# A cross-attention block with its up-projection computed as seven block products (Strassen's scheme) in place of eight

## The chip, the core and the metric

The kernel runs on one core of one Trainium2 chip. Its time is that of one execution on the device, in microseconds (us), from a median of three runs. Every profile is of one such execution. The engines are TensorE (PE, with its weight loads as PEld), VectorE (DVE), ScalarE (ACT), GpSimd (POOL) and SyncE (SP, which here only issues DMAs).

## The reference

One transformer block: cross attention and a feed-forward network, with 8 batches of 1024 query rows, 64 context rows per batch, width 512, 16 heads and a hidden width of 2048, in float32.

```python
q = layer_norm(x, ln1_g, ln1_b)
probs = softmax(mask((q @ wq + bq) @ (context @ wk + bk).T * scale))     # per head
x = x + (probs @ (context @ wv + bv)) @ wo + bo
h = layer_norm(x, ln2_g, ln2_b)
out = x + gelu(h @ w1 + b1) @ w2 + b2      # w1: 512 x 2048 (up), w2: 2048 x 512 (down)
```

## The kernel before

Each f32 operand of a matmul is held as two f16 halves, a high and a low part. A product is then three matmuls (high·high, high·low, low·high) that accumulate in one PSUM bank. Every large product is written that way (`triple`, line 1135).

The 8192 query rows are cut into 16 chunks of 512. A **slot** `slot(c, par, attn, ff, batch)` does the attention of chunk `c` and the feed-forward of chunk `c - 1`, so that the two fill each other's gaps. There are 17 slots: slot 0 has no feed-forward, slot 16 no attention. Each engine has its own copy of the slot, runs its instructions strictly in the order written, and waits on semaphores for the others.

The slot is laid out along 38 positions, two for each of 19 feed-forward groups `g`. In group `g` TensorE does up-projection number `g` (12 matmuls of 512 columns into one of the two banks of `ff1_ps`, line 1362), and, three groups behind (`LAG`), down-projection number `g - 3` (12 matmuls of 512 columns into `ff2_ps`, line 1384). Between the two, ScalarE applies gelu straight from PSUM (line 753), and VectorE splits the result into its f16 halves: a `tensor_scalar` (line 1114) and `low`, a `scalar_tensor_tensor` (line 829). The pairs go to four buffers `g_pair`.

The attention steps are hung into positions by the table `PLAN` (line 59), a list that every engine reads. The letters that matter here:

- Q: query projection of tile t (PE 12 matmuls), ACT copies with a bias (L691), DVE splits it (L1044, L1046).
- S: scores of row tile t (PE 24 short matmuls, L1298), DVE takes the row maxima and subtracts them (L1059, L1061; in even slots tile 0 also adds a mask, L1054). S of tile t waits until all earlier tiles are subtracted.
- E: exp on ACT (L699). It and gelu need different function tables, so each change between them is an `ACT_TABLE_LOAD`.
- U: DVE sums a row and takes the reciprocal (L1084, L1087); POOL then multiplies (`normalise`, L560).
- Z, L: ACT takes the high half of the probabilities (L711), DVE the low half (`low`); SP transposes both by DMA (L447).
- V: probabilities times values (PE, L1318); ACT and DVE bring the result to `act_T`.
- O: output projection of row tile t (PE 12 matmuls), DVE adds the residual (L1099) and takes the statistics of layer norm 2 (L796, L798, L801); POOL turns a variance into a reciprocal deviation (`rstd_of`, L511).
- G, D: layer norm 2 applied (DVE L818), high half on ACT (L687), low half on DVE (L825), transposed by DMA into `hT` for the next slot.
- N, A, C: statistics, application and halves of layer norm 1 for the next chunk.

At the end of each feed-forward, DVE adds `ff2_ps` to the residual, four tiles (L1128). POOL adds the two bias rows `bo` and `b2` early in each slot (L555, L566), when the first scores are there. W1 and W2 are turned into f16 halves in slots 0 and 1 (`convert`, L625 and L829) and stay in SBUF.

## Time and profile before

| | |
|---|---|
| median of 3 runs | 1868.91 us (1868.83 to 1869.32) |
| profiled execution, first to last instruction | 1864.5 us |
| PE busy | 1799.3 us (97%) |
| PE weight loads busy | 819.6 us (44%) |
| DVE busy | 1247.9 us (67%) |
| ACT busy | 640.5 us (34%) |
| POOL busy | 443.8 us (24%) |
| DMA, mean | 62 GB/s |

The profiled execution is 4.4 us shorter than the median of the runs, since its span leaves out what lies before the first and after the last instruction. Busy times are sums over all stages; the stages differ much from each other, which the rows further down show. An engine that is busy 67% of the span can be busy all the time in the stretch that matters.

### The profile page before, as it was taken

What the parts mean: (1) busy time and instruction counts of PE and PEld (TensorE: products, weight loads), DVE (VectorE), ACT (ScalarE), POOL (GpSimd) and SP (SyncE); (2) the same over time, 40 slices, a digit from 0 to 9 for tenths busy, and PEclk for the clock granted to TensorE, in tenths of its full rate; (3) what the DMA queues carried; (4) which work ended last, traced back from release to release, by engine and by line L of the source; (5) the groups of instructions that cost most, each with busy time, mean ns of one, the idle gap of its engine ahead of it and who ended that gap; (6) DMA issues with size and microseconds to landing.
All of it is one profiled execution on the core that took longest, in us unless ns stands there. A gap on an engine that the chain in (4) does not pass through costs nothing.

```text
span 1864.5 us, 26584 instructions
## 1 busy us (share of the span) xinstructions
PE 1799.3 (97%) x10213; PEld 819.6 (44%) x10213; DVE 1247.9 (67%) x1930; ACT 640.5 (34%) x799; POOL 443.8 (24%) x376
## 2 busy tenths in 40 slices
PE   6678899999999999999999999999999999999999
PEld 3233344444444444444444444444444444444444
DVE  6767757667675767757676676757677576866622
ACT  5654424242232424223242422324242232424211
POOL 2523114131320314122141313203141221413200
PEclk8878999999999999999999999999999999999999
DMA  8230232314123241412323131332413133231200
GB/s 288 54 105 12 46 91 46 91 23 79 35 60 77 46 91 23 78 36 57 80 46 91 19 81 38 57 80 46 91 21 77 40 57 79 46 91 19 50 23 23
DMA packets 287738, 116.27 MB, mean 62 GB/s; under 512 B 262616, under 2 KB 264192, under 8 KB 287616
## 3 DMA queue, kind: packets, MB, share of 16 engines
q1 hardware_dynamic: 287616, 114.61, 27.4%
q8 instruction: 80, 1.31, 0.3%
q14 instruction: 42, 0.34, 0.1%
HBM read 31.22 MB, written 16.78 MB: 26 GB/s over the span
## 4 chain that ended last, share of the span: by engine, by line
PE 90%; DVE 5%; POOL 1%; ACT 1%; DMA 1%; issue 1%; SPq 0%; DVEq 0%; ACTq 0%
PE ff_ps L1141 34%; PE ff_ps L1384 34%; PE at_ps L1141 18%; PE at_ps L1298 2%; PE at_ps L1318 1%; DVE w_all L829 1%; POOL arena L560 1%; DVE arena L829 0%; DVE xhat L818 0%; DMA arena<-in_L_xattn_wk 0%; PE ff_ps L1213 0%; DVE arena L1114 0%; DVE arena L1061 0%; PE at_ps L1213 0%; DVE smax L1059 0%
## 5 line engine op out<-in xcount | busy, mean ns | idle before, releaser
L1141 PE MATMUL ff_ps<-arena,w_all 128*128 128x512 f16 x3072 | 701.8, 381 | 2.3 <-DVE arena L829 2.3
L1384 PE MATMUL ff_ps<-w_all,arena 128*128 128x512 f16 x3072 | 698.0, 379 | 0.9 <-DVE arena L829 0.9
L1141 PEld LDWEIGHTS ff_ps<-arena,w_all 128*128 128x128 f16 x3072 | 300.4, 98 | 371.7 <-issue 15.6
L1384 PEld LDWEIGHTS ff_ps<-w_all,arena 128*128 128x128 f16 x3072 | 294.4, 98 | 358.6 <-issue 6.4
L753 ACT ACTIVATE arena<-ff_ps,b1p,scales 128x512 f32<-128x512 f32 x256 | 198.5, 775 | 634.6 <-PE ff_ps L1141 634.3
L1114 DVE TENSOR_SCALAR arena<-arena,scales 128x512 f16<-128x512 f32 x256 | 150.1, 586 | 215.6 <-ACT arena L753 215.5
L829 DVE SCALAR_TENSOR_TENSOR arena<-arena,scales 128x512 f16<-128x512 f32 x256 | 239.2, 934 | 9.1
L511 POOL TENSOR_TENSOR rstd<-ve,minus_half 128x1 f32<-128x1 f32 x128 | 85.6, 669 | 561.1 <-DVE ve L801 561.1
L555 POOL TENSOR_TENSOR x_sb<-x_sb,bo_row 128x512 f32<-128x512 f32 x64 | 92.6, 1477 | 359.8 <-PE at_ps L1298 350.5
L687 ACT ACTIVATE norm_hl<-xhat 128x512 f16<-128x512 f32 x120 | 73.9, 628 | 287.6 <-DVE xhat L818 287.6
L560 POOL TENSOR_TENSOR arena<-arena,rsum 128x1024 f32<-128x1024 f32 x64 | 124.8, 1971 | 176.1 <-DVE rsum L1087 176.1
L1141 PE MATMUL at_ps<-act_T,wq_hi 128*128 128x512 f16 x496 | 150.0, 384 | 9.9 <-DMA act_T<-norm_hl 9.9
L1141 PE MATMUL at_ps<-wo_hi,act_T 128*128 128x512 f16 x512 | 156.9, 383 | 2.1 <-DVE act_T L829 2.1
L1044 DVE CAST qT<-arena 128x512 f16<-128x512 f32 x64 | 31.3, 489 | 125.8 <-ACT arena L691 125.8
L691 ACT ACTIVATE arena<-at_ps,bqp,scales 128x512 f32<-128x512 f32 x64 | 49.7, 778 | 159.5 <-PE at_ps L1141 155.9
L1141 PE MATMUL at_ps<-wo_lo,act_T 128*128 128x512 f16 x256 | 98.1, 383 | 0.0
L1141 PE MATMUL at_ps<-act_T,wq_lo 128*128 128x512 f16 x248 | 95.1, 384 | 0.0
L829 DVE SCALAR_TENSOR_TENSOR act_T<-at_ps,act_T 128x512 f16<-128x512 f32 x68 | 43.9, 685 | 65.3 <-ACT act_T L714 65.3
L566 POOL TENSOR_TENSOR arena<-arena,b_row 128x512 f32<-128x512 f32 x64 | 87.3, 1394 | 0.9 <-DVE xhat L818 0.9
L825 DVE TENSOR_TENSOR norm_hl<-xhat,norm_hl 128x512 f16<-128x512 f32 x120 | 83.2, 693 | 5.1 <-ACT norm_hl L687 3.6
L1059 DVE TENSOR_REDUCE smax<-at_ps 128x16 f32<-128x1024 f32 x54 | 64.9, 1202 | 26.9 <-PE at_ps L1298 26.9
L1099 DVE SCALAR_TENSOR_TENSOR arena<-at_ps,scales,x_sb 128x512 f32<-128x512 f32 x64 | 48.0, 749 | 49.6 <-PE at_ps L1141 44.4
(154 smaller groups left out, 1377.3 us busy)
## 6 DMA issues: line engine op xcount, KB each, us to landing
x_sb<-in_x SPq DMA_DIRECT2D x64, 256.0 KB, 2.8
out_x<-arena SPq DMA_DIRECT2D x64, 256.0 KB, 2.1
w_all<-in_L_xattn_w SPq DMA_DIRECT2D x6, 1024.0 KB, 11.6
arena<-in_L_xattn_w SPq DMA_DIRECT2D x2, 1024.0 KB, 15.8
v_sb<-v_sb SPq DMA_DIRECT2D x6, 192.0 KB, 3.0
arena<-in_ctx SPq DMA_DIRECT2D x1, 1024.0 KB, 5.2
arena<-in_L_xattn_wk SPq DMA_DIRECT2D x1, 1024.0 KB, 7.4
arena<-in_L_xattn_wq SPq DMA_DIRECT2D x1, 1024.0 KB, 7.4
```

The costliest lines, as they stand in the source:

```text
L511: nc.gpsimd.tensor_tensor(rstd[:, n:n + 1], ve[:, n:n + 1], minus_half[:, :], ALU.pow).then_inc(ln_rstd, 1)
L555: nc.gpsimd.tensor_tensor(x_sb[:, t], x_sb[:, t], bo_row[:, :], ALU.add).then_inc(xb_set, 1)
L560: nc.gpsimd.tensor_tensor(pr, pr, rsum[:, t, :].unsqueeze(2).to_broadcast([P, HEADS, SC]), ALU.mult).then_inc(p_norm, 1)
L566: nc.gpsimd.tensor_tensor(x1[1 - par][:, t], x1[1 - par][:, t], b2_row[:, :], ALU.add).then_inc(x1b_set, 1)
L687: nc.scalar.activation(norm_hl[:, t, 0], xhat[:, t % 2], ACT.Copy).then_inc(n_hi, 1)
L753: nc.scalar.activation(gelu_full[g % 2], ff1_ps[:, g % 2, :], ACT.Gelu, bias=b1p[:, g:g + 1], scale=col(C1)).then_inc(g_full, 1)
L825: nc.vector.tensor_tensor(norm_hl[:, t, 1], xhat[:, t % 2], norm_hl[:, t, 0], ALU.subtract).then_inc(n_lo, 1)
L829: nc.vector.scalar_tensor_tensor(lo, src, factor, hi, ALU.mult, ALU.subtract).then_inc(done, 1)
L1059: nc.vector.tensor_reduce(smax[:, t, :], scores, AX_X, ALU.max).then_inc(s_max, 1)
L1114: nc.vector.tensor_scalar(pair[:, 0, :], gelu_full[g % 2], col(SG), None, ALU.mult).then_inc(g_hi, 1)
L1141: last = nc.tensor.matmul(out_ap, s, m, start=(i == 0), stop=(i == n - 1))
L1384: last = nc.tensor.matmul(ff2_ps[:, t, :], pair[:, s, rows], m[:, j], start=(j == 0 and i == 0), stop=(j == NJ - 1 and i == 2))
```

## The change

The 512 hidden columns of four `j` form a stage; a slot has four stages of eight positions (`HOOKS`), 32 in all. In a stage the up-projection is a product of 2 x 2 blocks: 256 of the 512 rows of `h`, 256 of its 512 columns, and 256 of the 512 columns of that part of W1. It is done by Winograd's form of Strassen's scheme, seven block products of sums of blocks. Each is 12 matmuls of 256 columns.

- TensorE: `product(st, i)`, i = 0 to 6. Products 0, 2, 4, 5 accumulate in bank X of `ff1_ps`, products 1, 3, 6 in bank Y. Products 2, 4 and 5 wait until ACT has copied X (`part_set`), product 3 waits for DVE's sum `c11`, product 6 for `c22`, product 0 of the next stage for `even_set`, its product 1 for `c12_set`. The down-projection of the stage before (`down`, 16 times 3 matmuls of 512 columns) is placed between the products.
- ACT: per stage three copies of bank X (512 wide; the last sum of X goes straight through gelu), four gelus of 256 and two of 512 in place of four of 512, and seven DMA issues (`load_w1`).
- DVE: per stage three additions of bank Y and a copy (512 wide). The splitting of the gelu results stays.
- The second layer norm: steps G and D become G, R and M. POOL forms four sums of row and column blocks for each pair of row tiles (`row_block_sums`), ACT and DVE take the halves of three own blocks (R) and four summed blocks (M). SP transposes 2 x 1536 and 2 x 2048 columns instead of 4 x 1024.
- Weights: W1 is scaled, summed and split in slots 0 and 1 by ACT, DVE and POOL (`w1_split`, `w1_mix`, `w1_lows`), stored in DRAM as 4 pieces of 7 x 256 KB, and read back in every stage, block by block, into a ring of seven blocks.
- The additions of `ff2_ps` to the residual move from the end of a slot to after the first stage of the next; an 18th slot finishes the last down-projection. `PLAN` is set to the new positions.
- Scales are changed by powers of two for the larger sums.

```diff
-LAG = 3
-GROUPS = NJ + LAG
...
+STAGES = 4
+HOOKS = 8
+SUMS = 7
...
-    7: [("Q", 0), ("Q", 1), ("Q", 2), ("Q", 3)],
-    8: [("S", 0)], 10: [("S", 1)], 11: [("E", 0), ("E", 1)], 12: [("S", 2)],
-    13: [("U", 0), ("U", 1)], 14: [("S", 3)],
-    15: [("Z", 0), ("Z", 1), ("L", 0), ("L", 1), ("E", 2), ("E", 3)],
-    16: [("U", 2), ("U", 3)],
-    18: [("Z", 2)], 19: [("Z", 3), ("L", 2), ("L", 3)],
-    23: [("V", 0), ("V", 1)], 24: [("V", 2), ("V", 3)],
-    25: [("O", 0), ("O", 1), ("G", 0), ("O", 2), ("G", 1), ("D", 0), ("O", 3), ("G", 2), ("D", 1),
-         ("G", 3), ("D", 2), ("D", 3)],
-    27: [("N", 0), ("N", 1), ("N", 2), ("N", 3)],
-    29: [("A", 0), ("A", 1), ("C", 0), ("A", 2)], 30: [("C", 1), ("A", 3), ("C", 2)], 31: [("C", 3)],
+    3: [("Q", 0), ("Q", 1), ("Q", 2), ("Q", 3)],
+    4: [("S", 0)], 6: [("S", 1)], 7: [("E", 0), ("E", 1)], 8: [("S", 2)],
+    9: [("U", 0), ("U", 1)], 10: [("S", 3)],
+    11: [("Z", 0), ("Z", 1), ("L", 0), ("L", 1), ("E", 2), ("E", 3)],
+    12: [("U", 2), ("U", 3)],
+    14: [("Z", 2)], 15: [("Z", 3), ("L", 2), ("L", 3)],
+    19: [("V", 0), ("V", 1)], 20: [("V", 2), ("V", 3)],
+    21: [("O", 0), ("O", 1), ("G", 0), ("O", 2), ("G", 1), ("R", 0), ("O", 3), ("G", 2), ("G", 3), ("R", 1)],
+    22: [("N", 0), ("N", 1), ("N", 2), ("N", 3)],
+    23: [("M", 0)], 24: [("M", 1)],
+    25: [("A", 0), ("A", 1), ("C", 0), ("A", 2)], 26: [("C", 1), ("A", 3), ("C", 2)], 27: [("C", 3)],
...
+            def row_block_sums(c, u):
+                pool.wait_ge(ln_out, 8 * c + (TT + 2 * u + 2))
+                one, two = norm2_rows(2 * u), norm2_rows(2 * u + 1)
+                s3, s4, s2, s1 = (sums32[u][:, n * HALF:(n + 1) * HALF] for n in range(4))
+                nc.gpsimd.tensor_tensor(sums32[u][:, 0:D], one, two, ALU.subtract).then_inc(row_sums, 1)
+                nc.gpsimd.tensor_tensor(s1, two[:, 0:HALF], two[:, HALF:], ALU.add).then_inc(row_sums, 1)
+                pool.wait_ge(row_sums, 8 * c + (4 * u + 1))
+                nc.gpsimd.tensor_tensor(s4, s3, s4, ALU.add).then_inc(row_sums, 1)
+                nc.gpsimd.tensor_tensor(s2, two[:, HALF:], s3, ALU.subtract).then_inc(row_sums, 1)
...
+                for t in range(3):
                     rstd_of(c, TT + t)
-                if not isinstance(c, int) or c < NCHUNK - 1:
+                row_block_sums(c, 0)
+                rstd_of(c, TT + 3)
+                row_block_sums(c, 1)
...
+                    def reload(*which):
+                        if not last and not late:
+                            for i in which:
+                                load_w1(i, (d + 1) % N1)
+                    def part(n, into):
+                        act.wait_ge(x_ps, 4 * st + (n + 1))
+                        nc.scalar.activation(into, ff1_ps[:, 0, :], ACT.Copy).then_inc(part_set, 1)
+                    def gelu(out, src, j):
+                        return nc.scalar.activation(out, src, ACT.Gelu, bias=b1p[:, 4 * d + j:4 * d + j + 1],
+                                                    scale=col(C1))
+                    if ff:
+                        if is_slot(c, 1) and d in (1, 2):
+                            act.wait_ge(w1_stored, 16 * (d + 2))
+                        wait(act, c22_set, st)
+                        part(0, parts[0])
+                        reload(0)
+                    hook(HOOKS * d)
+                    if ff:
+                        act.wait_ge(c11_set, st + 1)
+                        for q in range(2):
+                            gelu(pre[:, q, 0, 0], pre[:, q, 0, 0], 2 * q)
+                    hook(HOOKS * d + 1)
+                    if ff:
+                        wait(act, c12_set, st)
+                        part(1, parts[1])
+                        reload(1, 2)
+                    hook(HOOKS * d + 2)
+                    hook(HOOKS * d + 3)
+                    if ff:
+                        act.wait_ge(c11_set, st + 1)
+                        part(2, parts[0])
+                        reload(3, 4)
+                    hook(HOOKS * d + 4)
+                    hook(HOOKS * d + 5)
+                    if ff:
+                        act.wait_ge(x_ps, 4 * st + 4)
+                        if not late:
+                            act.wait_ge(g_lo, 4 * st - 2)
+                        gelu(pre[:, 0, 0, 1], ff1_ps[:, 0, 0:HALF], 0)
+                        gelu(pre[:, 1, 0, 1], ff1_ps[:, 0, HALF:], 2).then_inc(even_set, 1)
+                        reload(5)
+                    hook(HOOKS * d + 6)
+                    if ff:
+                        act.wait_ge(c12_set, st + 1)
+                        gelu(pre_j[1], pre_j[1], 1)
+                        gelu(pre_j[3], pre_j[3], 3).then_inc(odd_set, 1)
+                        reload(6)
...
+                def split_gelu(st, j, order):
+                    nc.vector.tensor_scalar(g_pair[j][:, 0, :], pre_j[j], col(SG), None, ALU.mult).then_inc(g_hi, 1)
+                    dve.wait_ge(g_hi, 4 * st + (order + 1))
+                    low(g_pair[j][:, 1, :], pre_j[j], col(SG), g_pair[j][:, 0, :], g_lo)
+                y = ff1_ps[:, 1, :].rearrange("p (q n) -> p q n", q=2)
+                part0, part1 = (v.rearrange("p (q n) -> p q n", q=2) for v in parts)
+                for d in range(STAGES if attn or ff else 1):
+                    st = 4 * c + (d - 4)
+                    before = not is_slot(c, 0) and not (is_slot(c, 1) and d == 0)
+                    if before:
+                        dve.wait_ge(odd_set, st)
+                        split_gelu(st - 1, 1, 2)
+                    if ff:
+                        dve.wait_ge(y_ps, 3 * st + 1)
+                        dve.wait_ge(part_set, 3 * st + 1)
+                        if before:
+                            dve.wait_ge(g_lo, 4 * st - 2)
+                        nc.vector.tensor_tensor(pre[:, :, 0, 0], y, part0, ALU.add).then_inc(c11_set, 1)
+                    hook(HOOKS * d)
+                    if before:
+                        wait(dve, ff2_done, 4 * st - 4)
+                        split_gelu(st - 1, 3, 3)
+                    for h in range(1, 5):
+                        hook(HOOKS * d + h)
+                    if ff:
+                        dve.wait_ge(y_ps, 3 * st + 2)
+                        dve.wait_ge(part_set, 3 * st + 3)
+                        if before:
+                            dve.wait_ge(g_lo, 4 * st)
+                        nc.vector.tensor_tensor(pre[:, :, 1, 1], y, part0, ALU.add).then_inc(c22_set, 1)
+                    hook(HOOKS * d + 5)
+                    if ff:
+                        dve.wait_ge(y_ps, 3 * st + 3)
+                        nc.vector.tensor_tensor(pre[:, :, 1, 0], y, part1, ALU.add).then_inc(c12_set, 1)
+                    hook(HOOKS * d + 6)
+                    if ff:
+                        dve.wait_ge(even_set, st + 1)
+                        split_gelu(st, 0, 0)
+                        split_gelu(st, 2, 1)
+                    hook(HOOKS * d + 7)
+                    if d == 0 and not is_slot(c, 0) and not is_slot(c, 1):
+                        for t in range(TT):
+                            dve.wait_ge(ff2_done, 16 * c + (t + 1 - 16 - 4))
+                            if t == 0:
+                                dve.wait_ge(x1b_set, 4 * c - 4)
+                            old = x1[par][:, t]
...
+                    pe.wait_ge(w1_loaded[i], 16 * (st + 1))
+                    if i == 0 and st % STAGES == 0:
+                        for n in range(TT):
+                            pe.wait_ge(h_moved[n], 16 * c)
+                    if i == 0:
+                        wait(pe, even_set, st)
+                    elif i == 1:
+                        wait(pe, c12_set, st)
+                    elif i in X_ORDER:
+                        pe.wait_ge(part_set, 3 * st + X_ORDER[i])
+                    elif i == 3:
+                        pe.wait_ge(c11_set, st + 1)
+                    else:
+                        pe.wait_ge(c22_set, st + 1)
+                    on_x = i in X_ORDER
+                    for q in range(2):
+                        out_ap = ff1_ps[:, 0 if on_x else 1, q * HALF:(q + 1) * HALF]
+                        cols_of = slice(q * P, (q + 1) * P)
+                        n = 0
+                        for k in range(2):
+                            for s, m in ((0, 0), (0, 1), (1, 0)):
+                                last = nc.tensor.matmul(out_ap, w1_ring[:, i, k, s, cols_of], left(1 - par, i, m, k),
+                                                        start=(n == 0 and q == 0 and i in (0, 1, 3)),
+                                                        stop=(n == 5 and q == 1),
+                                                        skip_group_check=i not in (0, 1, 3))
+                                n += 1
+                    last.then_inc(x_ps if on_x else y_ps, 1)
...
+                    products(0, 1)
+                    downs(0)
+                    hook(HOOKS * d)
+                    downs(1, 2)
+                    hook(HOOKS * d + 1)
+                    products(2, 3)
+                    downs(3)
+                    hook(HOOKS * d + 2)
+                    downs(4, 5, 6)
+                    hook(HOOKS * d + 3)
+                    products(4)
+                    downs(7)
+                    hook(HOOKS * d + 4)
+                    downs(8, 9, 10)
+                    hook(HOOKS * d + 5)
+                    downs(11)
+                    products(5, 6)
+                    hook(HOOKS * d + 6)
+                    downs(12, 13, 14, 15)
+                    hook(HOOKS * d + 7)
```

## Rows read from the trace of the kernel before

**Rows 1.** The page: busy time, share of the span, and instructions of each engine.

```profile
PE 1799.3 (97%) x10213; PEld 819.6 (44%) x10213; DVE 1247.9 (67%) x1930; ACT 640.5 (34%) x799; POOL 443.8 (24%) x376
```

**Rows 2.** Busy by stretch: slots 0; 1; 2 to 15; 16; last row within a slot.

```profile
core 0: us, PE busy (x) PEld busy (x) DVE busy (x) ACT busy (x) POOL busy (x), PEclk, DMA share, GB/s
0.00:120.89 120.89, 75.34 (x470) 35.63 (x470) 87.36 (x180) 70.10 (x95) 46.05 (x44) 0.82 0.56 168
120.89:253.62 132.73, 116.50 (x624) 51.09 (x625) 100.22 (x159) 55.19 (x76) 27.90 (x24) 0.92 0.24 47
253.62:1778.05 1524.43, 1524.43 (x8738) 695.44 (x8737) 1036.78 (x1556) 502.74 (x612) 369.85 (x308) 1.00 0.27 57
1778.05:1864.50 86.45, 83.03 (x385) 37.45 (x383) 23.50 (x38) 12.45 (x16) 0.00 (x0) 0.99 0.07 24
1369.27:1396.05 26.78, 26.78 (x188) 12.73 (x185) 26.01 (x26) 13.77 (x14) 15.74 (x11) 1.00 0.09 17
```

**Rows 3.** Timeline of PE, slot 12: start us, length us, engine, line, operation, count.

```profile
1319.18 2.75 PE L1141 MATMUL ff_ps<-arena,w_all 128*128 128x512 f16 x12
1321.77 2.75 PE L1384 MATMUL ff_ps<-w_all,arena 128*128 128x512 f16 x12
...
1368.49 0.84 PE L1298 MATMUL at_ps<-arena,qT 64*128 64x128 f16 x24
1369.27 2.76 PE L1384 MATMUL ff_ps<-w_all,arena 128*128 128x512 f16 x12
```

**Rows 4.** Timeline of DVE, slot 12, scores to softmax sums, then statistics.

```profile
1373.03 1.49 DVE L1114 TENSOR_SCALAR arena<-arena,scales 128x512 f16<-128x512 f32 x1
...
1376.12 1.21 DVE L1059 TENSOR_REDUCE smax<-at_ps 128x16 f32<-128x1024 f32 x1
...
1378.50 1.56 DVE L1114 TENSOR_SCALAR arena<-arena,scales 128x512 f16<-128x512 f32 x1
...
1385.22 1.21 DVE L1084 TENSOR_REDUCE ssum<-arena 128x16 f32<-128x1024 f32 x1
...
1386.64 1.16 DVE L1084 TENSOR_REDUCE ssum<-arena 128x16 f32<-128x1024 f32 x1
...
1390.34 0.50 DVE L1114 TENSOR_SCALAR arena<-arena,scales 128x512 f16<-128x512 f32 x1
...
1391.55 2.35 DVE L829 SCALAR_TENSOR_TENSOR qT<-arena,qT 128x1024 f16<-128x1024 f32 x2
...
1434.82 0.69 DVE L796 BATCH_NORM_STATS2 stats<-x_sb 128x6 f32<-128x512 f32 x1
...
1439.03 0.49 DVE L1114 TENSOR_SCALAR arena<-arena,scales 128x512 f16<-128x512 f32 x1
```

**Rows 5.** Timeline of ACT, slot 12: the exp of tiles 2 and 3.

```profile
1392.96 2.19 ACT L699 ACTIVATE arena<-arena,scales 128x1024 f32<-128x1024 f32 x2
```

**Rows 6.** Groups by line and form: busy us, mean ns, idle before.

```profile
L1128 DVE SCALAR_TENSOR_TENSOR arena<-ff_ps,scales,arena 128x512 f32<-128x512 f32 x64 | 43.6, 744 | 54.5 <-PE ff_ps L1384 54.5
L818 DVE TENSOR_SCALAR xhat<-arena,mv,rstd 128x512 f32<-128x512 f32 x64 | 34.9, 545 | 2.1 <-POOL rstd L511 0.3
L687 ACT ACTIVATE norm_hl<-xhat 128x512 f16<-128x512 f32 x120 | 73.9, 628 | 287.6 <-DVE xhat L818 287.6
L714 ACT ACTIVATE act_T<-at_ps 128x512 f16<-128x512 f32 x64 | 34.7, 594 | 46.1 <-PE at_ps L1318 45.7
L578 POOL TENSOR_TENSOR w_all<-arena,w_all 128x512 f16<-128x512 f32 x4 | 5.5, 1376 | 17.4 <-ACT arena L669 17.2
```

**Rows 7.** Timeline of PE in slot 1, after a wait for a transpose.

```profile
209.34 1.48 PE L1318 MATMUL at_ps<-arena 64*32 64x512 f16 x24 [5.46 <-DMA arena<-qT]
210.75 4.82 PE L1141 MATMUL ff_ps<-arena,w_all 128*128 128x512 f16 x12
```

**Rows 8.** The queue of SP: one DMA issue; then DMA issues by kind.

```profile
1433.16 0.41 SPq L452 DMA_DIRECT2D x_sb<-in_x  x1
...
w_all<-in_L_xattn_w SPq DMA_DIRECT2D x6, 1024.0 KB, 11.6
```

More of the change, by code:

```diff
@@ L774, in _ @@
+            slots(act, slot)
         @block.vector
@@ L1122, in slot @@
[L1122 to L1131 removed]
+                    aside(c, position)
@@ L1133, in _ @@
+            slots(dve, slot)
         @block.tensor
@@ new lines, in slot, with products, downs @@
+                for d in range(STAGES if attn or ff else 1):
+                    st = 4 * c + (d - 4)
+                    def products(*which):
+                        if ff:
+                            for i in which:
+                                product(st, i)
+                    def downs(*which):
+                        if c > 0 and st > 0:
+                            for n in which:
+                                down(st - 1, n)
+                    products(0, 1)
[17 more added lines that the diff above has]
+                    downs(12, 13, 14, 15)
+                    hook(HOOKS * d + 7)
```

574 lines of the change are left out of this document (337 added, 237 removed), and 4 rows, old and new, of the table PLAN_FIRST.

## The prediction

> **What bounds the kernel now.** The page's first part says TensorE is busy 97% [rows 1]; the busy table by stretch says where the rest is. Slots 2 to 15 last 1524.43 us and PE is busy for all of it, at a granted clock of 1.00, so 108.89 us a slot with no wait at all. The gaps lie in slot 0 (75.34 of 120.89 us) and slot 1 (116.50 of 132.73) [rows 2]. So a change of PE's work shows one for one in 14 slots, as long as no new wait appears. The timeline gives PE's pace: twelve matmuls of 512 columns every 2.59 us (1321.77 - 1319.18), 215.8 ns each; 24 score matmuls take 0.78 us [rows 3].
>
> The cover for a new wait is what DVE leaves. Its 67% hides a stretch of 26.78 us, from the first scores to the softmax sums, in which it is busy for 26.01 us [rows 1, 2]. Nothing waits there now because the feed-forward runs three groups ahead and gives buffers to both sides. The change takes just this distance away, as its waits show.
>
> **What PE saves.** 512 columns at 2.4 GHz (granted clock 1.00) are 213.3 ns, so 2.5 of the 215.8 ns come on top. A matmul of 256 columns costs 107.9 ns if the 2.5 halve and 109.2 if they stay; I take 109.2. A stage was 48 x 215.8 = 10.36 us and becomes 84 x 109.2 = 9.17. The gain is 1.19 us a stage, 4.74 a slot, and a slot without waits would be 104.15 us. A product is 1.31 us, a down step (3 matmuls) 0.65, its group of four 2.59. A weight load (819.6 us / 10213 = 80 ns [rows 1]) still fits under 109.
>
> *TensorE: Matmul & The Clock Gate* of the Trainium skill, section "Back-to-back issue gap", gives 131 ns for sustained matmuls of 512 columns and 81 for 128. By a line through these, 256 columns would cost 98 ns, and the seven products (8.2 us) more than the eight (6.3). The trace has 215.8 ns where that table has 131, and agrees with the same section's N/2.4 + 2.5, so I leave the table out.
>
> **What DVE and ACT get.** Estimates from the nearest rows: DVE: 12 additions per slot, one PSUM and one SBUF source. The nearest row is the residual sum, 0.744 us, with a pitch near 0.7 [rows 6]: +8.6 us. R and M (2 x (512 + 256) and 2 x 1024 columns for 4 x 512) add about 2. That is 1036.78 / 14 = 74 us before [rows 2] and 85 after, of some 104. ACT: 12 copies at 0.594 us [rows 6], half gelus and R, M: +11 us; 28 DMA issues at 0.41 [rows 8]: +11.5, on 36 us. POOL: about 7 us. No engine is full over the slot. What counts is the order inside a stage. I walk the three places where a product waits for a long list.
>
> *Place A, from product 6 of stage 0 to product 5 of stage 1.* PE's own work between them: three score steps at 0.78 = 2.34, products 0 to 4 at 1.31 = 6.55, sixteen down steps at 0.648 = 10.36: 19.3 us. Product 5 waits for ACT's third copy, which stands behind position 11 (Z, Z, E, E). The chain on DVE and ACT is: c12 0.7 and 0.2 latency; maxima and subtraction of S 2.38 (1378.50 - 1376.12); two splits, one while POOL adds biases, 3.09 (1376.12 - 1373.03), one free, 1.2 (1391.55 - 1390.34) [rows 4]; four residual sums 2.7 [rows 6], which now stand here; a split 1.2; c11 0.7; S 2.38; a split 1.2; then from the first U to the last exp 9.93 us (1385.22 to 1392.96 + 2.19) [rows 4, 5]; the copy 0.6 [rows 6]. Sum 26.3, wait 7.0. If POOL takes nothing from DVE it is 5.1.
>
> *Behind it:* product 6 needs c22, which follows two more U: 0.7. In even slots S of tile 0 with its mask delays c22 of stage 0: 0.3 on the mean.
>
> *Place B, from the last output projection (O3, stage 2) to product 3 of stage 3.* PE's own work: products 5, 6, 0, 1, 2 6.55 and eight down steps 5.2: 11.7 us. DVE is held by R0, which waits for ACT behind G1 (1.0 for 768 columns in two instructions, from 0.628 for 512 [rows 6]); R0 itself 1.05 (from 1.18 for 1024 [rows 4], in two instructions); then O3 1.8 (0.75 and statistics 1.05); two G 1.1; ACT's R1 1.0; R1 1.05; c12 0.7; four N 4.2 (1439.03 - 1434.82); two splits 2.4; M0 1.2; a split 1.2; c11 0.7 [rows 4, 6]. Sum 17.4, wait 5.7. R and M are operations the trace before doesn't have; at nothing (lower bound) the wait is 1.2, and with POOL's sums on DVE's port as in the slow split (3.09 for 1.2) it is about 8.
>
> *Place C, product 4 of stage 3.* It waits for ACT's second copy, behind A2. From c11: M1 1.2, split 1.2, A, A 1.1, C0 0.7, A2 0.55, ACT 0.63, copy 0.6 = 6.0, against PE's 3.9: 2.1.
>
> Sum: 0.3 + 7.0 + 0.7 + 5.7 + 2.1 = 15.8 us of waits; the slot is 104.15 + 15.8 = 120.0.
>
> *The clock.* After a wait of 5.46 us the same 24 matmuls took 1.48 us instead of 0.84 and the next twelve 4.82 instead of 2.75 [rows 7], 2.7 us lost at the lower level. Waits of 4 to 5 us stand twice in my slot, but part of what is lost lies under DVE's chain. I take 1.5, bounds 0 and 5. **Slot: 121.5 us.**
>
> The DMAs (7 x 256 KB per stage, 70 GB/s on top of 57 [rows 2]) are issued a stage ahead; I cost them at nothing. Uncovered they delay the transposes in front of V, up to 5.5 us a slot as in slot 1 [rows 7].
>
> **Ends.** Slot 0 gets one W1 piece: ACT 4 + 7 instructions at 0.63 to 0.7, seven subtractions on POOL at 1.376 us = 9.6 [rows 6], a store of 1.8 MB and a load (11.6 us for 1 MB, queueing included [rows 8]). Part hides under the output projection. I take +14 (bounds 0, 30): 135. Slot 1 must bring three more pieces through the same chain, each about 12 of engines and 10 to 20 of store, the next split waiting for the store, and ACT waits in order: 70 to 95 us in front of its last stage, against some 73 that PE needs to get there; it has one stage of downs less (-10.4). From 132.7 I take 160 (bounds 125, 190). The last four stages have no attention, 19.53 x 4 = 78, and the downs of the last one 10.4, with the end as before 3.5.
>
> **The sum.** 135 + 160 + 14 x 121.5 (1701) + 78.1 + 10.4 + 3.5 = 2088 us of span, against 1864.5; with the 4.4 around it **2093 us** against the median of 1868.9, 12% slower.
>
> **The rivals.**
>
> 1. *PE stays the bound* (faster). One mechanism: product 5 of stage 1 and product 3 of stage 3 get their inputs within PE's own 19.3 and 11.7 us. Then 14 x 104.5 = 1463, and the total 135 + 160 + 1463 + 92 + 4.4 = 1854. It decides at waits of 1.4 us a slot together; the break-even slot is 105.5. For it: DVE has 20% free over the slot. Against it: DVE's instructions in place A alone, without any wait, up to c22, sum to 24.7 us (those above, four U at 1.4, one more S, two L at 1.18) [rows 4, 6], over PE's 20.6 there. Chance 0.07.
> 2. *The chains are shorter*: POOL takes nothing from DVE, R and M cost little, no clock loss: 1.9 + 4 + 1.5 less, 114 a slot: 1596 + 391 = 1988. Chance 0.15.
> 3. *The forecast*, 118 to 125 a slot: 2040 to 2145. Chance 0.6.
> 4. *More waits than mine*: transposes in front of V or of the next slot late beside the ring, the clock low more often, slot 1 longer. 128 a slot and up, 2185 and more. Chance 0.15.
> 5. *The change doesn't do what it says*, the ring waits on each product because ACT issues it late: seven waits a stage would make 130 and more. Each load is issued a stage (some 25 us) ahead. Chance 0.03.
>
> From 0.2% up or down (3.7 us, what a measurement here can tell from none): faster 0.07, same 0.01, slower 0.92. The range leaves out rival 1, the far half of 4 and rival 5, and takes in 2 with a shorter set-up: 1955 to 2185.
>
> **What would show it.** Right: in slots 2 to 15 PE has idle time, the largest of it before the product that follows ACT's copy in stage 1 and around the change to stage 3, released by ACT and DVE; groups of twelve 256-column matmuls with a pitch of 1.31 us; DVE without idle time from the first residual sum to c22; granted clock under 1.00 behind the waits. Wrong: a PE busy all the time with a slot near 104, or a slot whose waits lie at DMAs.

## The result and the profile after

The changed kernel takes 2144.6 us (median of four runs, 2143.0 to 2148.3) against 1868.9: a ratio of 1.148, 95% interval 1.1466 to 1.1498. The forecast was 2093 within 1955 to 2185, and 0.92 for slower. The page's first part and the busy table by stretch (us; then busy us and instructions of PE, PEld, DVE, ACT, POOL; granted clock, DMA share, GB/s), cut at the starts of slots 1, 2 and 16 as [rows 2] is:

```profile
PE 1810.2 (84%) x12501; PEld 1064.7 (50%) x12501; DVE 1385.4 (65%) x2154; ACT 814.1 (38%) x1179; POOL 597.8 (28%) x532
```

```profile
0.00:144.12 144.12, 73.18 (x454) 34.30 (x455) 94.39 (x181) 74.19 (x103) 64.99 (x59) 0.77 0.62 179
144.12:319.67 175.55, 110.97 (x720) 65.02 (x721) 120.52 (x166) 79.18 (x120) 64.55 (x53) 0.81 0.49 129
319.67:2052.04 1732.37, 1537.38 (x10753) 909.15 (x10752) 1135.61 (x1752) 639.11 (x920) 468.24 (x420) 0.96 0.49 117
2052.04:2144.20 92.16, 88.64 (x577) 56.27 (x575) 34.87 (x57) 21.62 (x36) 0.00 (x0) 1.00 0.27 85
```

No engine is near being full, as PE was in [rows 1]: PE fell from 97% to 84%. In slots 2 to 15 PE was busy for all of 1524.43 us and now idles 195.0 of 1732.4, and the granted clock there fell from 1.00 to 0.96. A slot went from 108.9 to 123.7 us. The set-up is longer too: slot 0 by 23.2 us, slot 1 by 42.8. Here are PE's waits in one steady slot (slot 10, 1311.11 to 1435.00; timeline of PE, the time idle and its releaser in brackets), where [rows 3] had none:

```profile
1338.84 1.47 PE L1649 MATMUL ff_ps<-arena,w_ring 128*128 128x256 f16 x12 [0.52 <-DVE arena L1388]
...
1348.08 0.81 PE L1671 MATMUL ff_ps<-w_all,arena 128*128 128x512 f16 x3 [1.67 <-DVE arena L1405]
...
1365.73 4.32 PE L1649 MATMUL ff_ps<-arena,w_ring 128*128 128x256 f16 x24 [4.03 <-ACT arena L946]
...
1372.48 2.78 PE L1649 MATMUL ff_ps<-arena,w_ring 128*128 128x256 f16 x24
...
1383.52 0.84 PE L1593 MATMUL at_ps<-arena 64*32 64x512 f16 x24 [1.10 <-DMA arena<-qT]
...
1408.05 2.95 PE L1649 MATMUL ff_ps<-arena,w_ring 128*128 128x256 f16 x24 [2.37 <-ACT arena L949]
...
1415.09 4.02 PE L1671 MATMUL ff_ps<-w_all,arena 128*128 128x512 f16 x9 [4.09 <-DVE arena L1055]
...
1425.25 1.47 PE L1649 MATMUL ff_ps<-arena,w_ring 128*128 128x256 f16 x12 [0.37 <-ACT arena L946]
```

They sum to 14.2 us. Two products are 24 matmuls of 256 columns: 2.78 us undisturbed, 4.32 behind the wait of 4.03. Behind the wait of 4.09, nine down matmuls take 4.02 us; at 215.8 ns each they are 1.9. Here the fall of the clock is paid on top of the wait; the section on the prediction shows slots where it isn't.

### The profile page after: what moved, and what is told of

It reads as the page before. It is cut to its first block, busy times and chain, and to the rows that moved or that the text cites. A ratio compares the mean times of both kernels' runs of the same rounds, so it can differ in the third digit from the quotient of the medians.

```text
span 2144.2 us, 33045 instructions
## 1 busy us (share of the span) xinstructions
PE 1810.2 (84%) x12501; PEld 1064.7 (50%) x12501; DVE 1385.4 (65%) x2154; ACT 814.1 (38%) x1179; POOL 597.8 (28%) x532
## 4 chain that ended last, share of the span: by engine, by line
PE 42%; DVE 19%; issue 12%; POOL 10%; DMA 6%; ACT 6%; DVEq 3%; SPq 2%; ACTq 1%; POOLq 0%
PE at_ps L1418 13%; PE ff_ps L1671 13%; PE ff_ps L1649 13%; DMA arena<-qT 4%; POOL arena L689 3%; POOL x_sb L678 3%; POOL arena L683 3%; DVEq L1020 2%; DVE arena L1358 2%; SPq L499 2%; DVE stats L1019 1%; DVE arena L1055 1%; ACT arena L866 1%; DVE xhat L1045 1%; DVE arena L1327 1%
## 5 line engine op out<-in xcount | busy, mean ns | idle before, releaser
L1649 PE MATMUL ff_ps<-arena,w_ring 128*128 128x256 f16 x5376 | 681.4, 285 | 163.8 <-ACT arena L946 83.3
L1671 PE MATMUL ff_ps<-w_all,arena 128*128 128x512 f16 x3072 | 741.5, 389 | 68.8 <-DVE arena L1055 49.0
L1649 PEld LDWEIGHTS ff_ps<-arena,w_ring 128*128 128x128 f16 x5376 | 543.5, 102 | 324.5 <-issue 197.8
L949 ACT ACTIVATE arena<-arena,b1p,scales 128x256 f32<-128x256 f32 (+1 forms) x256 | 167.0, 700 | 276.8 <-DVE arena L1376 210.4
L1055 DVE SCALAR_TENSOR_TENSOR arena<-arena,scales 128x512 f16<-128x512 f32 x260 | 209.6, 806 | 9.1
L683 POOL TENSOR_TENSOR arena<-arena,rsum 128x1024 f32<-128x1024 f32 x64 | 121.8, 1925 | 251.5 <-DVE rsum L1334 251.5
L946 ACT ACTIVATE arena<-ff_ps 128x512 f32<-128x512 f32 x192 | 112.9, 588 | 137.1 <-PE ff_ps L1649 124.5
L1392 DVE TENSOR_TENSOR arena<-ff_ps,arena 128x512 f32<-128x512 f32 x64 | 44.0, 688 | 150.0 <-PE ff_ps L1649 150.0
L949 ACT ACTIVATE arena<-ff_ps,b1p,scales 128x256 f32<-128x256 f32 x128 | 65.0, 558 | 149.9 <-PE ff_ps L1649 149.7
L878 ACT ACTIVATE qT<-arena 128x1024 f16<-128x1024 f32 x62 | 65.1, 1052 | 88.8 <-POOL arena L683 88.8
L1418 PEld LDWEIGHTS at_ps<-act_T,wq_hi 128*128 128x128 f16 x496 | 49.0, 99 | 81.4 <-issue 24.8
```

The source lines that it names most:

```text
L683: nc.gpsimd.tensor_tensor(pr, pr, rsum[:, t, :].unsqueeze(2).to_broadcast([P, HEADS, SC]), ALU.mult).then_inc(p_norm, 1)
L878: nc.scalar.activation(prob_halves(c, t)[:, 0], probs[t], ACT.Copy, scale=PROB_SCALE).then_inc(z_hi, 1)
L946: nc.scalar.activation(into, ff1_ps[:, 0, :], ACT.Copy).then_inc(part_set, 1)
L949: return nc.scalar.activation(out, src, ACT.Gelu, bias=b1p[:, 4 * d + j:4 * d + j + 1], scale=col(C1))
L1055: nc.vector.scalar_tensor_tensor(lo, src, factor, hi, ALU.mult, ALU.subtract).then_inc(done, 1)
L1418: last = nc.tensor.matmul(out_ap, s, m, start=(i == 0), stop=(i == n - 1))
```

## Experiments: the order of the list

Theory *order*: the waits exist because the product's input stands behind a list of other steps on DVE and ACT; move these steps and the waits go. Rival *conserved slack*: DVE is nearly full between two products, so a wait that is removed comes back at the next one. *Place A* and *place B* are the prediction's: the stretch up to product 5 of stage 1, and the one around the change to stage 3. Other rivals: the ring's DMA traffic, and the narrow matmuls.

**e1, the next slot's statistics behind product 3's input.** Edit in the order table `PLAN`:

```
-    22: [("N", 0), ("N", 1), ("N", 2), ("N", 3)],
-    23: [("M", 0)], 24: [("M", 1)],
-    25: [("A", 0), ("A", 1), ("C", 0), ("A", 2)], 26: [("C", 1), ("A", 3), ("C", 2)], 27: [("C", 3)],
+    23: [("M", 0)], 24: [("M", 1), ("N", 0), ("N", 1), ("N", 2), ("N", 3)],
+    26: [("A", 0), ("A", 1), ("C", 0), ("A", 2)], 27: [("C", 1), ("A", 3), ("C", 2)], 28: [("C", 3)],
```

> The four N (statistics of the next chunk) move from position 22 to 24, behind M1; A and C move one position back. Nothing is computed otherwise. Theory 'order' (the time is lost where a product or a down step waits behind a long list on DVE): the list in front of the first down step of stage 3 is 4.2 us shorter, its wait of 4.09 us and the low clock behind it (about 2 us) go, while product 6 of stage 3 may wait 1 to 2 us; slot from 123.7 to 118.5-120.5, total 2075-2100. Theory 'ring' (the reloading of W1 slows what PE needs) and theory 'narrow' (256-column matmuls are what costs): both expect no change, 2140-2148.

Measured 2119.3 us (ratio 1.135, 1.1327 to 1.1373), 25 us less. The PE timeline in stage 3:

```profile
1386.87 2.95 PE L1648 MATMUL ff_ps<-arena,w_ring 128*128 128x256 f16 x24 [2.37 <-ACT arena L948]
1390.00 2.12 PE L1670 MATMUL ff_ps<-w_all,arena 128*128 128x512 f16 x9 [0.19 <-DVE arena L1054]
1394.19 1.47 PE L1648 MATMUL ff_ps<-arena,w_ring 128*128 128x256 f16 x12 [0.77 <-DVE arena L1375]
1405.63 4.45 PE L1648 MATMUL ff_ps<-arena,w_ring 128*128 128x256 f16 x24 [2.83 <-ACT arena L945]
```

The wait of 4.09 is 0.19, and the matmuls behind it take 2.12 us again. But 0.77 and 2.83 are new. The second stands before product 5: ACT's third copy now stands behind the high halves of all four tiles (L846), whose input DVE gives only after the four statistics. The slot fell by 2.1 us, and the time less than theory *order* expected (2075 to 2100).

**e2, the exp and its sums of tiles 2 and 3 behind ACT's copy.**

```
-    11: [("Z", 0), ("Z", 1), ("L", 0), ("L", 1), ("E", 2), ("E", 3)],
-    12: [("U", 2), ("U", 3)],
+    11: [("Z", 0), ("Z", 1), ("L", 0), ("L", 1)],
+    12: [("E", 2), ("E", 3)], 13: [("U", 2), ("U", 3)],
```

> In stage 1 the exp of tiles 2 and 3 moves from position 11 to 12, behind ACT's third copy of bank X, and the sums U2, U3 from 12 to 13. Nothing is computed otherwise. Theory 'order': product 5 of stage 1 no longer waits for a table load and two exps (3.5 us), its wait of 4.03 us falls under 1 us and the 1.5 us of low clock behind it goes; the wait of V for its transposes grows by up to 1.5 us. Slot 118.5-120.5, total 2075-2100. Theories 'ring' and 'narrow': 2140-2148.

Measured 2122.2 us (1.1365, 1.1333 to 1.1398), 22 less, again short of the 2075 to 2100 expected. In PE's timeline the wait of 4.03 is 0.54; three smaller ones follow:

```profile
1346.05 2.84 PE L1649 MATMUL ff_ps<-arena,w_ring 128*128 128x256 f16 x24 [0.54 <-ACT arena L946]
1351.88 2.78 PE L1649 MATMUL ff_ps<-arena,w_ring 128*128 128x256 f16 x24 [0.40 <-ACT arena L949]
1358.21 1.47 PE L1649 MATMUL ff_ps<-arena,w_ring 128*128 128x256 f16 x12 [1.47 <-ACT arena L946]
1360.78 1.47 PE L1649 MATMUL ff_ps<-arena,w_ring 128*128 128x256 f16 x12 [1.10 <-DVE arena L1376]
```

**e3, both edits.**

> Both moves together. Theory 'order': the two waits lie in different stages, so their gains add: slot 114-117, total 2010-2055, granted clock 0.96 and more over the span (0.936 in the changed kernel). A rival within it, 'conserved slack' (DVE is the bound, a wait removed comes back at the next product): less than half of it, total above 2090.

Measured 2089.5 us (1.119, 1.1171 to 1.1209): 55 us less, so the gains add (25 + 22). It is 35 us above what theory *order* expected and at the edge of the rival's (above 2090). The busy table over twelve steady slots, after and then e3:

```profile
355.75:1842.26 1486.51, 1318.68 (x9216) 779.48 (x9216) 977.12 (x1520) 548.70 (x792) 398.11 (x360) 0.96 0.49 117
```

```profile
353.34:1791.02 1437.68, 1295.95 (x9216) 765.83 (x9216) 998.54 (x1519) 547.04 (x792) 401.61 (x360) 0.98 0.51 121
```

The slot is 119.8 us for 123.9: 2.2 us less idle, 1.9 less PE busy with the same 9216 matmuls. The order theory holds in direction, and the rival in part: the two waits were 8.1 us together, and only 2.2 of idle time went; new ones of 0.2 to 2.6 us stand elsewhere.

**e7, e3 with R (ACT's and DVE's halves of the own blocks) one position later**, `21: ... ("R", 0) ... ("R", 1)` to `22: [("R", 0), ("R", 1)]`.

> The two moves of the run before, and both steps R (the halves of the second layer norm's own blocks) from position 21 to 22, behind ACT's gelus of X. Theory 'order': product 0 of stage 3 waits for ACT, which stands in R1 behind the last layer norm; its wait of 2.37 us goes, and with it the low clock behind it (1.7 us at times). Slot 115-117.5 against 119.8, total 2030-2060. Rival 'conserved slack': DVE has R then between c12 and the splits, the next down step waits as long, total 2080-2095.

Measured 2089.7 us (1.119, 1.1149 to 1.1232), nothing gained on e3. The wait of product 0 (2.37) is gone and this one stands there instead, in PE's timeline:

```profile
1377.65 2.12 PE L1671 MATMUL ff_ps<-w_all,arena 128*128 128x512 f16 x9 [2.36 <-DVE arena L1055]
```

Here the rival is right: 2.37 us became 2.36 at the next step.

**e6, the whole table rewritten**: the queries and scores one position or two earlier, three of the four exps at position 7 and the fourth behind ACT's third copy, R at 22, the statistics at 25 and 26 and A, C at 29, late in the last stage. In slot 1 alone, the steps of the second chunk's layer norm (`PLAN_SECOND`) also stand ahead of those of `PLAN` at the same position; so it is in e9 and e12.

```
...
+    2: [("Q", 0), ("Q", 1), ("Q", 2), ("Q", 3)],
+    3: [("S", 0)], 5: [("S", 1)], 6: [("S", 2)], 7: [("E", 0), ("E", 1), ("E", 2)], 8: [("S", 3)],
+    9: [("U", 0), ("U", 1), ("U", 2)],
+    11: [("Z", 0), ("Z", 1), ("L", 0), ("L", 1)],
+    12: [("E", 3)], 13: [("U", 3)],
...
+    22: [("R", 0), ("R", 1)], 23: [("M", 0)], 24: [("M", 1)], 25: [("N", 0), ("N", 1)], 26: [("N", 2), ("N", 3)],
+    29: [("A", 0), ("A", 1), ("C", 0), ("A", 2), ("C", 1), ("A", 3), ("C", 2), ("C", 3)],
...
-            return PLAN.get(position, []) + second
+            return second + PLAN.get(position, [])
```

> Only the table of positions is written anew, all computation stays: Q 2, S 3, 5, 6, 8, E 7 (three) and 12, U 9 (three) and 13, Z and L as before without E between them, O and G 21, R 22, M 23 and 24, N 25 and 26, A and C all at 29. Each list between two products is then shorter than TensorE's own work there by the durations of the trace. Theory 'order': slot 107-112, total 1925-1995, granted clock 0.98 or more in the steady slots. By the rival 'conserved slack' the slot stays above 117 (2050 and more). Neither expects it under the kernel before: a slot of 104.15 with no wait would give 144 + 176 + 1458 + 92 = 1870, since slots 0 and 1 have grown by 66 us, as much as 14 slots save.

Measured 2036.3 us (1.0915, 1.0888 to 1.0942), 108 us less than the changed kernel and the fastest version with seven products; still 9% over the kernel before, above the 1925 to 1995 of theory *order* and below the 2050 of its rival. Twelve slots of the busy table:

```profile
352.51:1741.37 1388.86, 1278.84 (x9218) 763.81 (x9217) 1005.41 (x1520) 547.65 (x793) 401.68 (x360) 0.99 0.53 126
```

115.7 us a slot, 9.2 of it idle. A wait of 2.35 us before a down step of stage 3 stands in every slot; the rest are four to eight pieces of 0.2 to 2.8 us, spread over the products and V. DVE is busy 84 us of 116.

**e9, e6 with R at 23 and M at 24.**

> The rewritten table, with R moved once more, from 22 to 23, behind the two splits that the first down steps of stage 3 wait for, and M both at 24. Theory 'order': the wait of 2.35 us before that down step goes, and the low clock behind it; product 3 of stage 3 may wait 1 to 2 us more. Slot 112.5-114.5 against 115.7, total 1985-2020. 'Conserved slack': 2030-2045.

Measured 2043.1 us (1.092, 1.0889 to 1.0951), no gain. The 2.35 of e6 is gone, and PE's timeline has these, both before a product 3:

```profile
1473.09 1.47 PE L1648 MATMUL ff_ps<-arena,w_ring 128*128 128x256 f16 x12 [1.67 <-DVE arena L1375]
1495.87 2.72 PE L1648 MATMUL ff_ps<-arena,w_ring 128*128 128x256 f16 x12 [3.00 <-DVE arena L1375]
```

The first stands in every slot, the second, of 3.0 to 7.6 us, in five of thirteen. Four slots of thirteen take 112.6 to 113.4 us, as theory *order* has it; most of the others lose it there, before V or before the query projection, and the total is the rival's (2030 to 2045).

## Experiments: single costs

**e5, the residual sums of the down-projection 8 columns wide.**

```
-nc.vector.scalar_tensor_tensor(old, ff2_ps[:, t, :], col(C2), old, ALU.mult, ALU.add
+nc.vector.scalar_tensor_tensor(old[:, 0:8], ff2_ps[:, t, 0:8], col(C2), old[:, 0:8], ALU.mult, ALU.add
                                ).then_inc(out_set, 1)
```

> Leaves out most of the four additions of the down-projection to the residual (8 of 512 columns are added), with the rest of the changed kernel as it is: 4 x 0.5 = 2.1 us less on DVE at one place, between product 6 of stage 0 and the third copy in stage 1. Theory 'list' (place A is a sum of DVE instructions, and each microsecond of it is one of TensorE's wait): the first down step of stage 1 waits 1.5 us less or not at all, product 5 waits about 2 us less than the two together (5.7) did before, slot 121-122.5 instead of 123.8, total 2100-2125. Rival 'ACT' (product 5 waits for ACT's own queue, tables and DMA issues, whatever DVE does): product 5's wait grows by what the first one loses, total 2138-2148.

Measured 2108.1 us in one run; 121.1 us a slot, 2.8 less. DVE's work fell by 25.4 / 12 = 2.1 us a slot. The two waits behind it shrink from 1.67 and 4.03 to 1.15 and 2.46, 2.1 together, by PE's timeline; one of 0.61 is new before product 6:

```profile
1326.95 0.81 PE L1671 MATMUL ff_ps<-w_all,arena 128*128 128x512 f16 x3 [1.15 <-DVE arena L1405]
1343.03 1.47 PE L1649 MATMUL ff_ps<-arena,w_ring 128*128 128x256 f16 x12 [2.46 <-ACT arena L946]
```

Of the 2.8 us, 1.8 are idle time and 1.0 faster matmuls. One us of DVE time in this list costs about one us of the slot, or more with the clock behind it, which is the prediction's reading of place A. Rival *ACT* expected no gain (2138 to 2148) and is out.

**e4, each ring load 32 of 1024 columns.**

```
-act.dma_start(w1_ring_all[:, i * QUARTER:(i + 1) * QUARTER],
-              w1_sums[piece, :, i * QUARTER:(i + 1) * QUARTER]).then_inc(w1_loaded[i], 16)
+act.dma_start(w1_ring_all[:, i * QUARTER:i * QUARTER + 32],
+              w1_sums[piece, :, i * QUARTER:i * QUARTER + 32]).then_inc(w1_loaded[i], 16)
```

> Leaves out most of each reload of the ring: every DMA that ACT issues brings 32 of 1024 columns, in the same number and at the same place, so that W1 is wrong from the second piece on. Theory 'order': only V's wait of 1.1 us and some first waits of slot 1 go, total 2110-2140. Theory 'ring' (115 MB more on the DMA engines are what slows the kernel): most of the 19.6 us lost per slot comes back, total under 2000.

Measured 2120.3 us in one run, 24 less. The table of twelve slots:

```profile
348.89:1818.52 1469.63, 1320.34 (x9216) 781.87 (x9216) 976.73 (x1519) 549.67 (x792) 397.77 (x360) 0.96 0.31 61
```

122.5 us a slot at 61 GB/s, for 123.9 at 117: the traffic costs 1.4 us a slot, the wait before V above all (1.10 in the slot shown, gone here). By the medians, the transposes of the normalised rows land after 3.5 us for 5.1, those of the probabilities after 4.6 for 5.1, those into `hT` after 4.3 in both. Of the waits of places A and B, 4.03 and 2.37 are unchanged. The 4.09 is 2.60 in the slot I looked at, but not for the traffic: the two products before it ran slowly (4.45 us for 2.95), which four slots of the changed kernel show as well. Theory *ring* (under 2000) is out.

**e8, the kernel before with each up-projection matmul of 512 columns as two of 256**, nothing else.

```
+for q in range(2):
+    side = slice(q * HALF, (q + 1) * HALF)
+    last = triple(ff1_ps[:, g % 2, side], [((w1_hi[:, k, cut], w1_lo[:, k, cut]),
+                                            (old[:, 0, k, side], old[:, 1, k, side]))
+                                           for k in range(KT)])
+last.then_inc(ff1_done, 1)
```

> The kernel before, with one change: each up-projection matmul of 512 columns is issued as two of 256 (6144 in place of 3072), all eight products kept. It measures the price of narrow matmuls by itself. Prediction's value, 109.2 ns each: 2 x 109.2 - 215.8 = 2.6 ns per pair, x 3072 = 8 us, total 1873-1877. Theory 'narrow' (a 256-column matmul is bound by its weight load or another fixed cost): at 120 ns it would be 74 us, total 1935 and more, and the seven products' saving of 76 us would never have been there.

Measured 1876.2 us (1.0043, 1.0026 to 1.006), 8.2 us more for 16 x 4 x 48 = 3072 pairs: 2.7 ns a pair, so a matmul of 256 columns is 109.2 ns, and theory *narrow* (1935 and more) is out. The page:

```profile
PE 1809.5 (96%) x13285; PEld 1122.7 (60%) x13285; DVE 1248.5 (67%) x1930; ACT 640.5 (34%) x799; POOL 443.8 (24%) x376
```

## Experiments: the set-up

Slot 0's growth is one wait and what stands before it, by PE's timeline of the changed kernel. The same rows show slot 1's:

```profile
126.26 0.58 PE L1443 MATMUL ff_ps<-on_diagonal,ones 4*128 4x4 f32 x2 [10.04 <-DVE on_diagonal L1068]
144.12 6.77 PE L1649 MATMUL ff_ps<-arena,w_ring 128*128 128x256 f16 x48 [17.27 <-DMA arena<-arena]
171.87 1.01 PE L1418 MATMUL at_ps<-act_T,wq_hi 128*128 128x512 f16 x2 [20.99 <-DMA act_T<-norm_hl]
...
198.66 2.71 PE L1649 MATMUL ff_ps<-arena,w_ring 128*128 128x256 f16 x12 [9.10 <-DVE arena L1388]
207.96 4.66 PE L1649 MATMUL ff_ps<-arena,w_ring 128*128 128x256 f16 x24 [5.70 <-DMA w_ring<-w_sums]
...
221.01 4.94 PE L1649 MATMUL ff_ps<-arena,w_ring 128*128 128x256 f16 x24 [5.58 <-ACT arena L946]
244.62 2.72 PE L1649 MATMUL ff_ps<-arena,w_ring 128*128 128x256 f16 x12 [10.65 <-ACT arena L946]
```

In the kernel before, the last wait of slot 0 was 2.3 us, and slot 1's waits were 9.85, 5.5 and 0.9. SP's queue tells where 17.27 is from: it waits for the store of the sums, issues their loads, and only then the four transposes of the second layer norm's halves and block sums:

```profile
120.59 0.43 SPq L531 DMA_DIRECT2D w_sums<-arena  x1
128.10 3.48 SPq L581 DMA_DIRECT2D w_ring<-w_sums  x7
131.71 5.39 SPq L510 DMA_TRANSPOSE arena<-arena  x2
137.21 4.70 SPq L518 DMA_TRANSPOSE arena<-arena  x2
```

**e10, the wait for the store and the seven loads moved from SP's queue to the end of ACT's slot 0.**

```
-                    sp.wait_ge(sums_ready, 3 + N1 + N2)
-                    sp.wait_ge(kv_out, 2 * KT)
-                    sp.wait_ge(w1_stored, 16)
-                    for i in range(SUMS):
-                        sp.dma_start(w1_ring_all[:, i * QUARTER:(i + 1) * QUARTER],
-                                     w1_sums[0, :, i * QUARTER:(i + 1) * QUARTER]).then_inc(w1_loaded[i], 16)
...
+                    if first and d == STAGES - 1:
+                        act.wait_ge(sums_ready, 3 + N1 + N2)
+                        act.wait_ge(kv_out, 2 * KT)
+                        act.wait_ge(w1_stored, 16)
+                        for i in range(SUMS):
+                            load_w1(i, 0)
```

> The changed kernel with one move in slot 0: the wait for the first stored weight sums and the seven loads behind it go from SP's queue to ACT's, so that SP's four transposes of the normalised rows no longer stand behind them (in the changed kernel SP waits 7.5 us for the store from 120.59, issues the loads until 131.6, and PE waits 17.27 us for the transposes). Theory 'queue': PE's wait of 17.27 us falls by about 6 us, and the time by 5 to 7 us, to some 2138. Rival 'load first': the products need the loaded sums and these are late as well, so the wait stays 15 us or more, released by the load, and the time is within 2 us of 2144.

Measured 2160.8 us (1.1564, 1.1543 to 1.1586): 16 us more, and both expectations are wrong. PE's wait grew to 20.75 us and still ends with the transposes. SP's queue:

```profile
120.70 8.35 SPq L510 DMA_TRANSPOSE arena<-arena  x2
129.18 15.20 SPq L518 DMA_TRANSPOSE arena<-arena  x2
```

The transposes start 11 us earlier and take 8.35 and 15.20 us in SP's queue instead of 5.39 and 4.70, now that they run beside the store (1.8 MB) and the loads, which land after 13.3 us at the median instead of 4.3. So both sides are slower together; that one slows the other is argued from this, since no run leaves one of them out. It explains some 3 of the 16 us. From the first query projection of slot 2 to that of slot 15, the kernel needs 12.5 us more (1623.2 for 1610.7), 1.0 us a slot, 0.7 of it idle time, though no instruction differs there; this remains open.

**e11, the split of the second weight piece behind the normalised rows' conversion**: `W1_SECOND_AT = {1: 1, 4: 2, 10: 3}` to `{2: 1, 4: 2, 10: 3}`.

> The changed kernel with one move in slot 1: the split of the second weight piece (ACT 11 instructions, four subtractions or additions of DVE, seven of POOL) stands behind the conversion of the normalised rows at position 2 and not ahead of it. Theory 'chain': these conversions stood 11 us late behind it (PE waits 20.99 us for their transposes, where the kernel before waits 9.85), so this wait falls by 8 to 11 us; the ring loads of that piece come later by as much, and some 5 us of the wait before product 5 of the next stage comes on top: the time falls by 3 to 10 us, to 2134 to 2141. Rival 'engines': PE waits later for the same sum, and the time is within 2 us of 2144.

Measured 2140.7 us (1.1452, 1.1431 to 1.1473). PE's timeline:

```profile
167.05 1.01 PE L1418 MATMUL at_ps<-act_T,wq_hi 128*128 128x512 f16 x2 [11.63 <-DMA act_T<-norm_hl]
```

20.99 became 11.63 as the chain theory said, and the waits behind it stayed (9.10, 5.76, 4.53, 10.13). Slot 0 was 3.5 us longer in this profile, and the intervals of this run and of the changed kernel overlap, so the gain of about 4 us in time is likely but not sure. The changed kernel's own executions differ by 5.

**e12, the table of e6 with the edits of e10 and e11.**

> The rewritten table (2036.3 us) with the moves of both other runs of this call. Theory: the gains of slots 0 and 1 add to it, since they lie outside the 14 steady slots: 2020 to 2031. Rival: the table's new order already took them (2034 to 2040). Neither comes near the 1868 of the kernel before, for which all waits of the steady slots and the set-up together would have to go.

Measured 2049.4 us (1.0958, 1.0931 to 1.0986), 13 more than e6, against the expectation of a gain; the two intervals just overlap. In the profiled executions (2050.6 for 2034.2 us of span) the start of slot 2's query projection comes 8.2 us later and from there to slot 15's it takes 9.9 us more. Slot 0 is only 1.5 us longer, so e10's move is not what fills the first part. Slot 1's first wait fell from 21.02 to 11.62 us as in e11, but with the new table two others grew, by PE's timeline (1.17 and 8.68 in e6):

```profile
192.24 1.46 PE L1572 MATMUL at_ps<-arena,qT 64*128 64x128 f16 x24 [8.08 <-DVE arena L1299]
211.13 2.72 PE L1648 MATMUL ff_ps<-arena,w_ring 128*128 128x256 f16 x12 [14.76 <-DVE arena L1387]
```

The 9.9 us behind slot 2's start are open, as in e10.

## Why the prediction was right, and which terms were off

**The arithmetic of PE** was right. The last stages, with no attention and no waits, run a stage in 19.53 us and the end in 92.2 (forecast 92.0); e8 gives the 109.2 ns that I took rather than 107.9. The Trainium skill, *TensorE: Matmul & The Clock Gate*, section "Back-to-back issue gap", has the table that I left out, 131 ns for 512 columns and 81 for 128. The 98 ns estimated from it for 256 columns don't fit the 109.2 of e8, and the same section's N/2.4 + 2.5 does.

**Places A, B, C.** Idle time in slots 2 to 15 is 195.0 / 14 = 13.9 us, forecast 15.8. Place A: 1.67 + 4.03 = 5.7 for 7.0. The 0.7 behind it appears as 0.61 and 0.54 in slots 2 and 3, where product 5 ran at full clock; in the others product 5 was slow and covered it. The wait of 0.52 on c22 of stage 0 stands in even slots only, as forecast (0.3 on the mean). The chain was of the size forecast (25.2 us from the sum c12 at 1340.35 to ACT's copy at 1365.58, for 26.3), and it ends as told, with ACT's exp ahead of the copy, by ACT's timeline (its first two rows also show two ring loads issued inside an activation):

```profile
1360.55 1.06 ACT L878 ACTIVATE qT<-arena 128x1024 f16<-128x1024 f32 x1 [0.66 <-POOL arena L683]
1360.66 0.82 ACTq L781 DMA_DIRECT2D w_ring<-w_sums  x2
1361.63 1.28 ACT L866 ACT_TABLE_LOAD   x1
1362.92 2.19 ACT L866 ACTIVATE arena<-arena,scales 128x1024 f32<-128x1024 f32 x2
1365.01 0.57 ACT L946 ACTIVATE arena<-ff_ps 128x512 f32<-128x512 f32 x1
```

Place B: 2.37 + 4.09 = 6.5 for 5.7, but at other consumers than forecast. I walked the list to product 3 of stage 3. The waits stand before product 0, which needs ACT's gelu of X behind R1, and before the first down steps, which need the two splits behind the four N; product 3 then doesn't wait. That the sums are near is in part luck. The step R was too cheap, by DVE's timeline:

```profile
1400.67 1.19 DVE L1321 TENSOR_TENSOR arena<-xhat,arena 128x512 f16<-128x512 f32 x1 [1.00 <-ACT arena L851]
1401.79 0.94 DVE L1323 TENSOR_TENSOR arena<-xhat,arena 128x256 f16<-128x256 f32 x1
...
1407.03 0.89 DVE L1321 TENSOR_TENSOR arena<-arena 128x512 f16<-128x512 f32 x1 [1.00 <-ACT arena L851]
1407.84 0.94 DVE L1323 TENSOR_TENSOR arena<-arena 128x256 f16<-128x256 f32 x1
1408.71 0.68 DVE L1392 TENSOR_TENSOR arena<-ff_ps,arena 128x512 f32<-128x512 f32 x1
```

R takes 2.1 and 1.8 us where I took 1.05. POOL computes the block sums at that time, and e9 shows what that costs: there R stands behind POOL's sums, POOL is idle beside it in 28 of its 32 executions, and DVE's timeline has

```profile
1357.56 0.68 DVE L1320 TENSOR_TENSOR arena<-xhat,arena 128x512 f16<-128x512 f32 x1
1358.16 0.41 DVE L1322 TENSOR_TENSOR arena<-xhat,arena 128x256 f16<-128x256 f32 x1
```

The same instructions take 0.68 and 0.41 us alone, and 0.89 to 1.19 and 0.94 beside POOL; an R alone is what I took. The addition with a PSUM source keeps its 0.68 beside POOL (1408.71). Place C was 0.37 in slot 10 and up to 1.5 in others, for 2.1. The transposes in front of V, costed at nothing, were 1.1 in this slot and 1.3 on the mean, and e4 puts the ring's whole traffic at 1.4 a slot.

**The clock** is the term that was mis-sized: 1.5 us a slot for 4.4, inside its bounds of 0 and 5. PE is busy 1537.4 / 14 = 109.8 us a slot where the same matmuls need 104.15, so 5.7 more. By the clock records of the trace, 139.9 us of slots 2 to 15 lie at the lower level, 1.2 GHz, and PE is busy in 124.3 of them. Matmuls take about twice as long there (twelve in 2.72 us for 1.47), so about half, 62 us or 4.4 a slot, is lost. The other 1.2 us are no clock, and I had them at nothing: twelve matmuls show 1.47 us before a wait and have a pitch of 1.31, so the end of the last one, 0.16 us, which otherwise lies under the next, is added at each of the 7.4 waits a slot. In e3 and e6 the clock costs 2.0 and 1.1 us a slot, with 11.8 and 9.2 idle.

My argument that part of the loss lies under DVE's chain held in four slots of fourteen. There the two products behind the wait of 2.37 already ran slowly (4.25 to 4.44 us for 2.95), and the next wait was 2.3 to 2.8 us in place of 3.8 to 4.1. In the others the slow matmuls stand behind the waits of 4.03 and 4.09, and little waiting comes after them to cover it.

**The ends.** Slot 0 was 144.1 us for 135 (+23 for +14, within the bounds), slot 1 175.6 for 160. I left out that the first piece's store, its loads and the transposes share one queue (17.27; by e10 another queue for the loads does not shorten it), and that the second piece's split stands ahead of the normalised rows (20.99; e11). Together they are 24.6 of the some 52 us by which the forecast was short of 2144.6. The slots give 14 x 2.2 = 31: 1.9 a slot too much for waits and 4.2 too little for slow matmuls and their ends, two errors that partly cancel. The 4.4 around the span was 1.8 in the profiled run; the executions of the kernel before on record have 1.7 to 1.9 as well, so the rest of its 4.4 was a profiled execution faster than the median.

**The rivals.** 1, PE stays the bound, is out: 14 us idle a slot. 2, shorter chains, is out as a whole. The forecast's case held, 123.7 within 118 to 125. Rival 4 named the right additions (clock, V, slot 1) at too high a price. Of the signs, DVE was to have no idle time from the first residual sum to c22; it has one gap of 1.23 us, where it waits for ACT's exp. Rival 5, the ring late at each product, did not occur in the steady slots; the only wait for a load is 5.70 us in slot 1.

**Could it win?** With no wait left in slots 2 to 15, at 104.15 us, the set-up and end as measured give 144.1 + 175.6 + 14 x 104.15 + 92.2 = 1870 us of span against 1864.5. The 66 us that the set-up costs is all that PE's saving of 14 x 4.74 = 66 brings. So no order of the list wins with this set-up. With a set-up as short as before's (253.6 us), the slots could cost 4.3 us over 104.15, waits and slow matmuls together; the best version, e6, has 11.6. These are estimates from the rows, and no run came near either.
